# Self attention: high part of the turned rows straight from the scaling copy, low part from the same PSUM bank, and a wait in two steps

## Chip, cores, metric

One core of a Trainium2 chip. The metric is device time in microseconds (us) of one execution, as the median of several runs. The core has five engines with queues of their own that meet only at semaphores: TensorE (PE; PEld are its weight loads), VectorE (DVE), ScalarE (ACT), GpSimd (POOL) and SyncE (SP, which issues the transfers).

## What is computed

A chain of blocks over 32 sequences of 64 tokens with 256 features: gated cross attention, feed forward, a memory gate, a decoder layer with two sets of weights (self attention, cross attention, experts), gated attention and feed forward again. The change touches only the self attention. Tokens are either "vision" (`vm`) or "language" rows, and each kind has its own weights:

```
h   = rms_norm(x) * ln_in_w
qkv = where(vm, h @ v_qkv, h @ l_qkv)          # 256 -> 768
q, k = apply_rotary(q, k)                      # 16 heads of 16
p   = softmax(causal(q @ k.T / 4))
x   = x + where(vm, (p @ v) @ v_dense, (p @ v) @ l_dense)
```

## The kernel before

The eight stages run one after another, each with its own queues and semaphores. Self attention is stage 3. It goes over the 2048 tokens in eight blocks of 256 (`BLK`), each of two tiles of 128 tokens (`k` = 0, 1). The order of the work on every engine is written out by hand: a `head` for block 0, a `step(u)` that a hardware loop repeats for blocks 1 to 7, and a `tail` (line 131, `sweep`). All loads of the next stage's weights are small here and go through SyncE.

In a block, VectorE normalises the rows and writes two copies of them, one with only the vision rows kept (`xv`), one with only the others (`xo`), into `xn` (lines 337, 338). TensorE turns them by transposes (`Turned.transpose`, line 360) into two PSUM banks of `ring_x`, so that features lie on partitions; each bank holds two chunks of 128 features by 256 tokens. ScalarE scales each chunk by the norm's gain into `y` in SBUF (`Turned.scale`, line 373). VectorE then splits `y` (`Turned.split`): a cast to the rounded type gives the high part `xh` (line 399), a subtraction the low part `xl` (line 401); each is done once for `xv` and once for `xo`. Precise products are three matmuls of such parts (`three`, lines 408 to 410): high by high, low by high, high by low. The projection of queries and keys (`project_qk`, lines 1514 to 1522) runs over four chunks, 0 and 1 from `xv`, 2 and 3 from `xo`, 12 matmuls of 512 columns for each tile; before the first one TensorE waits until both splits of the block are counted in `split_done`.

TensorE works one block behind with the rest of the attention. Its order in `step(u)` is: projection of tile 0 (block u), transposes of the probabilities of tile 0 (block u-1, line 475), projection of tile 1, weighing of the values, probabilities of tile 1, rotated rows and values (block u), scores, at the end the turning of the rows of block u+1 (`turn_rows`) and the output projection of block u-1 (`project_out`). VectorE's order at the end of a step is: `less_top` for both tiles (row maximum, line 443, and subtraction, line 448), `turned.split` for block u+1, `sums` for tile 0 (lines 457, 459), `add_experts` (lines 1444, 1449), `sums` for tile 1. GpSimd multiplies the probabilities `p_e` by the inverse sums (`divide`, line 463); TensorE's transposes of line 475 wait for it. ScalarE does `exp` of tile 0, `turned.scale` for block u+1, `exp` of tile 1.

In the last step the rows of a block 8 that does not exist are turned and split too; its place in `x` is padding.

Of the kernel before, what the change touches and what calls it, by code (L numbers as in the profile page):

```python
# [23 lines left out]
ALU = mybir.AluOpType  # L24
# [101 lines left out]
def first(t):  # L126

    return isinstance(t, int) and t == 0
# [10 lines left out]
def f32(part):  # L139

    return part.bitcast(F32)
# [199 lines left out]
class Turned:  # L341
# [52 lines left out]
    def split(self, dve, t):  # L394
        n = len(self.jobs)
        for j, job in enumerate(self.jobs):
            part = slice(j * DC, (j + 1) * DC)
            dve.wait_ge(self.ring.empty_of(job), self.ring.drained(job, t))
            dve.tensor_copy(self.xh[:, part, :], self.y[:, part, :]).then_inc(self.high_done, 1)  # L399
            dve.wait_ge(self.high_done, n * t + j + 1)  # L400
            dve.tensor_tensor(self.xl[:, part, :], self.y[:, part, :], f32(self.xh[:, part, :]), ALU.subtract)\  # L401
               .then_inc(self.split_done, 1)


def three(pe, out, stationary, moving, start, stop):

    (sh, sl), (mh, ml) = stationary, moving
    pe.matmul(out, sh, mh, start=start, stop=False)  # L408
    pe.matmul(out, sh, ml, start=False, stop=False)  # L409
    return pe.matmul(out, sl, mh, start=False, stop=stop)  # L410
# [1046 lines left out]
def self_attention(core, n):  # L1457
# [3 lines left out]
    XC = 2 * DC  # L1461
    HD = D // HEADS
    xn = place("xn", [P, BT, 2, D])
    y = place("y", [P, XC, BLK])
    xh, xl = (place(s, [P, XC, BLK], F32R) for s in ("xh", "xl"))
    by_cos, by_sin, turned_qk = (place(s, [P, BT, 2 * D]) for s in ("by_cos", "by_sin", "turned_qk"))
    q = place("q", [P, DC, BLK])
# [8 lines left out]
    qkv = [w.rearrange("p (c m) -> p c m", c=XC) for w in core.weight(n, "qkv")]  # L1476
    dense = [w.rearrange("p (c m) -> p c m", c=DC) for w in core.weight(n, "dense")]
    norm = Norm(core, n, "experts", "eps6", xn, ring_x, "xo")
    turned = Turned(core, n, norm, ring_x, ["xv", "xo"], y, xh, xl, f"g{n}", None)
    soft = Softmax(core, n, place, ring2, ["pt01", "pt11"])  # L1480
    following = NextWeights(core, n + 1)
    probs = lambda c, s: 4 * (s // 2) + 2 * c + s % 2
# [3 lines left out]
    with nc.Block() as block:  # L1486
# [26 lines left out]
        def _(pe):  # L1513
            def project_qk(t, k):
                job = f"qk{k}"
                if k == 0:
                    pe.wait_ge(turned.split_done, 2 * t + 2)
                pe_wait_free(pe, ring1, job, t)
                for c in range(XC):
                    done = three(pe, psum[:, ring1.bank(job), :], [p[:, c, tile(k)] for p in (xh, xl)],  # L1520
                                 [w[:, c, 0:2 * D] for w in qkv], c == 0, c == XC - 1)
                done.then_inc(ring1.full_of(job), 1)
# [111 lines left out]
        @block.scalar  # L1634
        def _(act):
            def copy(job, full, dst, src, last=True):
                if full is not None:
                    act.wait_ge(ring1.full_of(job), full)
                done = act.activation(dst, src, ACT.Copy)
                if last:  # L1640
                    done.then_inc(ring1.empty_of(job), 1)

            def keep_qk(t, k):

                job = f"rt{k}"
                act.wait_ge(ring1.full_of(job), ring1.filled(job, t))
                act.activation(q[:, :, tile(k)], psum[:, ring1.bank(job), 0:D].rearrange("p (c t) -> p c t", c=DC), ACT.Copy,
                               scale=0.25).then_inc(ring1.empty_of(job), 1)
                src = psum[:, ring1.bank(job), D:2 * D].rearrange("p (c b j) -> p c b j", c=DC, b=2)
                for h in range(4):  # L1650
                    done = act.activation(keys[:, 2 * k:2 * k + 2, :, h, :].rearrange("p b c j -> p c b j"), src, ACT.Copy,
                                          scale=core.hm4[:, h:h + 1])
                done.then_inc(ring1.empty_of(job), 1)

            def keep_output(t, k):
                output_high(act, core, ring2, f"av{k}", oh[:, :, tile(k)],
                            psum[:, ring2.bank(f"av{k}"), 0:D].rearrange("p (c t) -> p c t", c=DC), out_high, t)

            def head():
                turned.scale(act, 0)  # L1660
                act.wait_ge(cleared, 1)
                for k in range(BT):
                    keep_qk(0, k)
                    keep_values(copy, 0, 0, k)
                soft.exp(act, 0, 0)
                turned.scale(act, 1)
                soft.exp(act, 0, 1)

            def step(u):
                keep_probabilities(act, core, ring2, pt, u - 1, 0)  # L1670
                keep_output(u - 1, 0)
                keep_probabilities(act, core, ring2, pt, u - 1, 1)
                keep_qk(u, 0)
                keep_values(copy, 0, u, 0)
                keep_output(u - 1, 1)
                keep_qk(u, 1)
                keep_values(copy, 0, u, 1)
                soft.exp(act, u, 0)
                turned.scale(act, u + 1)
                soft.exp(act, u, 1)  # L1680

            def tail():
                for k in range(BT):
                    keep_probabilities(act, core, ring2, pt, NB - 1, k)
                    keep_output(NB - 1, k)

            sweep(act, head, step, tail)

        @block.vector
        def _(dve):  # L1690
            def copy(job, full, dst, src, last=True):
                if full is not None:
                    dve.wait_ge(ring1.full_of(job), full)
                done = dve.tensor_copy(dst, src)
                if last:
                    done.then_inc(ring1.empty_of(job), 1)

            def rotate(t, k):

                heads, half = 2 * HEADS, HD // 2  # L1700
                job = f"qk{k}"
                src = psum[:, ring1.bank(job), :].rearrange("p (h d) -> p h d", h=heads)
                sin = by_sin[:, k, :].rearrange("p (h d) -> p h d", h=heads)
                dve.wait_ge(ring1.full_of(job), ring1.filled(job, t))
                if not first(t):
                    dve.wait_ge(rotated, BT * t - BT + k + 1)
                dve.tensor_tensor(by_cos[:, k, :].rearrange("p (h d) -> p h d", h=heads), src,
                                  wide(core.rope[:, 0:HD], 1, heads), ALU.mult)
                dve.tensor_tensor(sin[:, :, 0:half], src[:, :, half:HD], wide(core.rope[:, HD:HD + half], 1, heads), ALU.mult)
                dve.tensor_tensor(sin[:, :, half:HD], src[:, :, 0:half], wide(core.rope[:, HD + half:2 * HD], 1, heads), ALU.mult)\  # L1710
                   .then_inc(ring1.empty_of(job), 1)

            def outputs(t, k):
                output_low(dve, core, ring2, f"av{k}", ol[:, :, tile(k)],
                           psum[:, ring2.bank(f"av{k}"), 0:D].rearrange("p (c t) -> p c t", c=DC), oh[:, :, tile(k)], out_high,
                           BT * t + k + 1, t)

            def head():
                norm.stats(dve, 0)
                norm.normalise(dve, 0)  # L1720
                turned.split(dve, 0)
                for k in range(BT):
                    rotate(0, k)
                norm.stats(dve, 1)
                norm.normalise(dve, 1)
                dve.wait_ge(cleared, 1)
                keep_values(copy, 1, 0, 0)
                soft.less_top(dve, 0, 0)
                keep_values(copy, 1, 0, 1)
                soft.less_top(dve, 0, 1)  # L1730
                turned.split(dve, 1)
                for k in range(BT):
                    soft.sums(dve, 0, k)

            def step(u):
                rotate(u, 0)
                norm.stats(dve, u + 1)
                outputs(u - 1, 0)
                rotate(u, 1)
                keep_values(copy, 1, u, 0)  # L1740
                norm.normalise(dve, u + 1)
                outputs(u - 1, 1)
                soft.less_top(dve, u, 0)
                keep_values(copy, 1, u, 1)
                soft.less_top(dve, u, 1)
                turned.split(dve, u + 1)
                soft.sums(dve, u, 0)
                add_experts(dve, core, ring2, ("d0", "d1"), mixed, u - 1)
                soft.sums(dve, u, 1)

            def tail():
                for k in range(BT):
                    outputs(NB - 1, k)
                add_experts(dve, core, ring2, ("d0", "d1"), mixed, NB - 1)

            sweep(dve, head, step, tail)


# [514 lines left out]
```

## Time and profile before

| | us |
|---|---|
| three runs | 1342.18, 1342.28, 1342.47 |
| median | 1342.28 |
| the profiled execution | 1343.62 |
| its span, first to last instruction | 1341.7 |
| busy in the span: TensorE / VectorE / ScalarE / GpSimd | 1168.2 / 814.1 / 530.8 / 428.6 |

The profile is one execution; its own time is 1.3 us above the median of the runs. Busy time sums the durations of an engine's instructions. Matmuls overlap, so their start times tell more than their durations: the pitch is the distance between starts. A timeline row may stand for several equal instructions in a row ("x4" at the end); its duration is then that of the whole group. In brackets stands how long the engine was idle before the row, and which instruction's end released it. PEclk is the granted TensorE clock as a share of 2.4 GHz; 0.50 is 1.2 GHz.

### The profile page before, as it was taken

The numbers are of one execution on the slowest core, as the hardware profiler recorded it, in microseconds if no ns is written. First come the engines' busy times: TensorE is split into PE (matmuls) and PEld (weight loads), VectorE is DVE, ScalarE is ACT, GpSimd is POOL, SyncE is SP. The second block draws the span as 40 slices with busy tenths as digits, with TensorE's granted clock in tenths as the row PEclk, the third lists the DMA queues.
The fourth block names the chain that finished last, engine by engine and source line by source line (L and its number), as shares of the span: only waits on it lengthen the run. The fifth ranks groups of instructions, "written<-read, shape, count | busy, mean of one in ns | idle before, by whom it ended". The sixth has DMA issues, their size and how long they took to land. (4 is left out here: it accounts for less than half of the span.)

```text
span 1341.7 us, 33416 instructions
## 1 busy us (share of the span) xinstructions
PE 1168.2 (87%) x12944; PEld 1042.5 (78%) x12944; DVE 814.1 (61%) x1567; ACT 530.8 (40%) x1040; POOL 428.6 (32%) x575
## 2 busy tenths in 40 slices
PE   4999998899895788886566759999997999997998
PEld 4899998899784566664344548999997899996998
DVE  5554544566585687875799965445442645544665
ACT  3656654222441444543444431111112656563222
POOL 4443341111352324242354433333332433431000
PEclk7999999899997899997677769999998999998999
DMA  6131121000110000000101100000000311311000
GB/s 211 42 78 39 45 72 32 8 7 5 32 31 2 3 3 1 3 2 17 33 16 33 33 12 13 12 12 23 12 12 8 79 41 39 78 39 32 16 23 23
DMA packets 47926, 41.10 MB, mean 31 GB/s; under 512 B 3400, under 2 KB 41488, under 8 KB 47760
## 3 DMA queue, kind: packets, MB, share of 16 engines
q1 hardware_dynamic: 47648, 40.52, 10.7%
q8 instruction: 26, 0.43, 0.1%
q14 instruction: 12, 0.10, 0.0%
q10 hardware_dynamic: 240, 0.06, 0.0%
HBM read 21.69 MB, written 2.10 MB: 18 GB/s over the span
## 5 line engine op out<-in xcount | busy, mean ns | idle before, releaser
L408 PE MATMUL psum<-p_xh,w_h 128*128 128x256 f32 (+2 forms) x912 | 264.2, 290 | 25.7 <-DVE p_xl L401 19.1
L409 PE MATMUL psum<-p_xl,w_h 128*128 128x256 f32 (+2 forms) x912 | 261.6, 287 | 0.0
L410 PE MATMUL psum<-p_xh,w_l 128*128 128x256 f32 (+2 forms) x912 | 261.6, 287 | 0.0
L463 POOL TENSOR_TENSOR p_e<-p_e,p_inverse 128x1024 f32<-128x1024 f32 x64 | 121.8, 1904 | 285.2 <-DVE p_inverse L459 285.2
L408 PEld LDWEIGHTS psum<-p_xh,w_h 128*128 128x128 f32 (+2 forms) x912 | 173.6, 190 | 30.6 <-DVE p_xl L401 22.3
L409 PEld LDWEIGHTS psum<-p_xl,w_h 128*128 128x128 f32 (+2 forms) x912 | 174.0, 191 | 0.4
L410 PEld LDWEIGHTS psum<-p_xh,w_l 128*128 128x128 f32 (+2 forms) x912 | 174.1, 191 | 0.0
L443 DVE TENSOR_REDUCE p_top<-psum 128x16 f32<-128x1024 f32 x64 | 77.9, 1217 | 130.6 <-PE psum L809 128.8
L484 ACT ACTIVATE p_pt<-psum 128x512 f32<-128x512 f32 x128 | 72.2, 596 | 114.0 <-PE psum L475 113.7
L408 PE MATMUL psum<-w_h,p_hid_h 128*128 128x256 f32 (+1 forms) x352 | 111.7, 317 | 0.0
L409 PE MATMUL psum<-w_l,p_hid_h 128*128 128x256 f32 (+1 forms) x352 | 109.7, 312 | 0.0
L410 PE MATMUL psum<-w_h,p_hid_l 128*128 128x256 f32 (+1 forms) x352 | 109.6, 311 | 0.0
L475 PE MATMUL psum<-cols,p_e 128*128 128x128 f32 x512 | 83.0, 308 | 30.2 <-DVE p_ol L497 20.7
L475 PEld LDWEIGHTS psum<-cols,p_e 128*128 128x128 f32 x512 | 64.1, 157 | 49.0 <-DVE p_ol L497 21.4
L373 ACT ACTIVATE p_y<-psum,cols 128x256 f32<-128x256 f32 x154 | 69.1, 514 | 75.9 <-PE psum L360 74.9
L408 PE MATMUL psum<-w_h,p_oh 128*128 128x256 f32 (+1 forms) x304 | 97.1, 319 | 1.2 <-issue 1.2
L409 PE MATMUL psum<-w_l,p_oh 128*128 128x256 f32 (+1 forms) x304 | 91.3, 300 | 0.0
L410 PE MATMUL psum<-w_h,p_ol 128*128 128x256 f32 (+1 forms) x304 | 90.8, 299 | 0.0
L1106 ACT ACTIVATE p_hid<-psum 128x512 f32<-128x512 f32 x64 | 38.3, 599 | 131.1 <-PE psum L410 131.1
L2132 ACT ACTIVATE p_silu<-psum 114x256 f32<-114x256 f32 (+1 forms) x48 | 18.4, 384 | 173.0 <-PE psum L410 173.0
L453 ACT ACTIVATE p_e<-p_e 128x1024 f32<-128x1024 f32 x64 | 67.9, 1061 | 47.5 <-DVE p_e L448 47.3
L360 PE MATMUL psum<-cols,p_xn 128*128 128x128 f32 x308 | 50.5, 302 | 40.1 <-DVE p_xn L338 17.3
(196 smaller groups left out, 2871.5 us busy)
## 6 DMA issues: line engine op xcount, KB each, us to landing
p_vals<-p_staged SPq DMA_DIRECT2D x64, 256.0 KB, 4.0
w_raw<-in_w SPq DMA_DIRECT2D x24, 256.0 KB, 3.6
w_raw<-in_w SPq DMA_DIRECT2D x8, 536.0 KB, 3.5
w_raw<-in_w SPq DMA_DIRECT2D x8, 384.0 KB, 3.3
raw_w<-in_w SPq DMA_DIRECT2D x4, 512.0 KB, 7.4
out<-x SPq DMA_DIRECT2D x8, 256.0 KB, 2.1
x<-in_x SPq DMA_DIRECT2D x1, 1792.0 KB, 13.7
raw_w<-in_w SPq DMA_DIRECT2D x1, 1024.0 KB, 15.6
```

Source lines behind the costliest of these rows:

```text
L360: done = pe.transpose(c.psum[:, bank, (ch * BT + k) * P:(ch * BT + k + 1) * P], self.norm.xn[:, k, j, ch * P:(ch + 1) * P], c.col("ident"))
L373: done = act.activation(self.y[:, j * DC + ch, :], c.psum[:, self.ring.bank(job), ch * BLK:(ch + 1) * BLK], ACT.Identity, bias=bias, scale ...
L408: pe.matmul(out, sh, mh, start=start, stop=False)
L409: pe.matmul(out, sh, ml, start=False, stop=False)
L410: return pe.matmul(out, sl, mh, start=False, stop=stop)
L443: dve.tensor_reduce(self.top[:, k, :], self.scores(k), AX.X, ALU.max).then_inc(self.top_done, 1)
L453: act.activation(self.e[:, k], self.e[:, k], ACT.Exp).then_inc(self.exp_done, 1)
L463: pool.tensor_tensor(self.e[:, k], self.e[:, k], wide(self.inverse[:, k, :], 2, SEQ), ALU.mult)\
L475: done = pe.transpose(core.psum[:, ring.bank(job), q * P:(q + 1) * P], soft.e[:, k, 2 * pair:2 * pair + 2, :], core.col("ident"))
L484: act.activation(pt[:, k, 4 * i:4 * i + 4, :], core.psum[:, ring.bank(job), :], ACT.Copy)\
L1106: act.activation(hid[:, 2 * i:2 * i + 2, :], psum[:, ring.bank(job), :], ACT.Gelu).then_inc(ring.empty_of(job), 1)
L2132: act.activation(silu[0:size, f % 2, :], psum[0:size, ring_g.bank(job), 0:BLK], ACT.Silu).then_inc(silu_done, 1)
```

## The change

A class `Halved` replaces `Turned` in this stage alone. ScalarE's scaling copy writes `xh` itself, rounded, and `y` is gone (`high_of_bank`). VectorE makes `xl` from the PSUM bank: the chunk times the gain, minus `xh`, in one scalar-tensor-tensor step for each chunk (`low_of_bank`); only then the bank counts as empty. TensorE waits for these two counts one after the other, for `xv` before chunk 0 and for `xo` before chunk 2 of the first tile.

```
+class Halved(Turned):
+    def high_of_bank(self, act, t):
+        c = self.core
+        for j, job in enumerate(self.jobs):
+            act.wait_ge(self.ring.full_of(job), self.ring.filled(job, t))
+            if not first(t):
+                act.wait_ge(self.ring.empty_of(job), self.ring.drained(job, t - 1))
+            for ch in range(DC):
+                done = act.activation(self.xh[:, j * DC + ch, :], c.psum[:, self.ring.bank(job), ch * BLK:(ch + 1) * BLK], ACT.Copy,
+                                      scale=c.col(self.gain)[:, ch:ch + 1])
+            done.then_inc(self.high_done, 1)
+    def low_of_bank(self, dve, t):
+        c, n = self.core, len(self.jobs)
+        for j, job in enumerate(self.jobs):
+            dve.wait_ge(self.high_done, n * t + j + 1)
+            for ch in range(DC):
+                done = dve.scalar_tensor_tensor(self.xl[:, j * DC + ch, :], c.psum[:, self.ring.bank(job), ch * BLK:(ch + 1) * BLK],
+                                                c.col(self.gain)[:, ch:ch + 1], f32(self.xh[:, j * DC + ch, :]),
+                                                ALU.mult, ALU.subtract)
+            done.then_inc(self.ring.empty_of(job), 1)
...
-    turned = Turned(core, n, norm, ring_x, ["xv", "xo"], y, xh, xl, f"g{n}", None)
+    turned = Halved(core, n, norm, ring_x, ["xv", "xo"], None, xh, xl, f"g{n}", None)
...
-                if k == 0:
-                    pe.wait_ge(turned.split_done, 2 * t + 2)
                 pe_wait_free(pe, ring1, job, t)
                 for c in range(XC):
+                    if k == 0 and c % DC == 0:
+                        rows = "xv" if c == 0 else "xo"
+                        pe.wait_ge(ring_x.empty_of(rows), ring_x.drained(rows, t))
...
-                turned.scale(act, u + 1)
+                turned.high_of_bank(act, u + 1)
...
-                turned.split(dve, u + 1)
+                turned.low_of_bank(dve, u + 1)
```

In the listings below the names in brackets are the semaphores that an instruction waits for; semaphores are used again from stage to stage, so a name tells which one it is and not what it is for. Line numbers of the kernel after are 25 to 26 higher from line 405 on.

On VectorE, at the end of `step(u)`, from the second tile's maximum to the sums, before:

```order
L443 TENSOR_REDUCE p_top<-psum 128x16 [waits t0_high]
L447 REGISTER_ALU [waits t0_split]
L448 TENSOR_TENSOR p_e<-psum,p_top 128x1024 [waits ctx_kept]
L399 CAST p_xh<-p_y 128x512 [waits w0_landed0]
L401 TENSOR_TENSOR p_xl<-p_y,p_xh 128x512 [waits w0_pool_low]
L399 CAST p_xh<-p_y 128x512 [waits w0_landed1]
L401 TENSOR_TENSOR p_xl<-p_y,p_xh 128x512 [waits w0_pool_low]
L457 TENSOR_REDUCE p_total<-p_e 128x16 [waits s0_top]
```

and after:

```order
L469 TENSOR_REDUCE p_top<-psum 128x16 [waits t0_high]
L473 REGISTER_ALU [waits t0_split]
L474 TENSOR_TENSOR p_e<-psum,p_top 128x1024 [waits ctx_kept]
L425 SCALAR_TENSOR_TENSOR p_xl<-psum,cols,p_xh 128x256 [waits w0_pool_low]
L425 SCALAR_TENSOR_TENSOR p_xl<-psum,cols,p_xh 128x256
L425 SCALAR_TENSOR_TENSOR p_xl<-psum,cols,p_xh 128x256 [waits w0_pool_low]
L425 SCALAR_TENSOR_TENSOR p_xl<-psum,cols,p_xh 128x256
L483 TENSOR_REDUCE p_total<-p_e 128x16 [waits s0_top]
```

The split stays where it was, between `less_top` and the sums; four steps stand for four others, and `w0_pool_low` (here `high_done`) is now counted by ScalarE.

On TensorE, at the top of `step(u)`, the first projection, before:

```order
L416 REGISTER_ALU [waits blank]
L408 MATMUL psum<-w_h,p_xh 128x512 [waits x_landed]
L409 MATMUL psum<-w_l,p_xh 128x512
L410 MATMUL psum<-w_h,p_xl 128x512
L408 MATMUL psum<-w_h,p_xh 128x512
L409 MATMUL psum<-w_l,p_xh 128x512
L410 MATMUL psum<-w_h,p_xl 128x512
L408 MATMUL psum<-w_h,p_xh 128x512
```

and after:

```order
L1545 REGISTER_ALU [waits x_landed]
L434 MATMUL psum<-w_h,p_xh 128x512 [waits w0_landed0]
L435 MATMUL psum<-w_l,p_xh 128x512
L436 MATMUL psum<-w_h,p_xl 128x512
L434 MATMUL psum<-w_h,p_xh 128x512
L435 MATMUL psum<-w_l,p_xh 128x512
L436 MATMUL psum<-w_h,p_xl 128x512
L434 MATMUL psum<-w_h,p_xh 128x512 [waits w0_landed1]
```

The one wait for the whole split (`blank`) has become two, on the counts of the two banks of `ring_x` (`w0_landed0`, `w0_landed1`), the second one six matmuls into the projection.

## Rows read from the trace of the kernel before

**Rows 1.** Stage of self attention: stretch, length, busy time (count) of each engine, PEclk, DMA.

```profile
422.00:633.00 211.00, 169.37 (x1576) 127.54 (x1576) 152.05 (x309) 91.86 (x212) 68.03 (x85) 0.93 0.01 2
```

**Rows 2.** TensorE's waits from 424 to 625 us: total, times, longest.

```profile
PE psum L408 <- DVE p_xl L401: 14.5, 8, 4.0
...
PE psum L475 <- POOL p_e L463: 6.7, 7, 4.7
```

**Rows 3.** Timeline of TensorE at a boundary: start, duration, instruction, [idle before <- releaser].

```profile
476.73 0.40 PE L410 MATMUL psum<-w_h,p_ol 128*128 128x512 f32 x1
478.42 0.49 PE L408 MATMUL psum<-w_h,p_xh 128*128 128x512 f32 x1 [1.30 <-DVE p_xl L401]
...
481.09 0.40 PE L410 MATMUL psum<-w_h,p_xl 128*128 128x512 f32 x1
481.82 1.09 PE L475 MATMUL psum<-cols,p_e 128*128 128x128 f32 x8 [0.33 <-POOL p_e L463]
```

**Rows 4.** Timeline of VectorE at the same boundary.

```profile
476.08 0.42 DVE L399 CAST p_xh<-p_y 128x512 fp32r<-128x512 f32 x1
...
478.21 1.21 DVE L457 TENSOR_REDUCE p_total<-p_e 128x16 f32<-128x1024 f32 x1
...
480.06 0.88 DVE L1444 SCALAR_TENSOR_TENSOR x<-psum,not_vm,x 128x256 f32 x2 [0.36 <-issue]
480.85 0.87 DVE L1449 SCALAR_TENSOR_TENSOR x<-psum,vm,x 128x256 f32 x2
```

**Rows 5.** Timeline of GpSimd: the product in block 1 and at this boundary.

```profile
454.70 3.76 POOL L463 TENSOR_TENSOR p_e<-p_e,p_inverse 128x1024 f32<-128x1024 f32 x2 [10.71 <-DVE p_inverse L459]
...
479.78 1.91 POOL L463 TENSOR_TENSOR p_e<-p_e,p_inverse 128x1024 f32<-128x1024 f32 x1 [10.59 <-DVE p_inverse L459]
```

**Rows 6.** Timeline of VectorE ahead of the stage: scalar-tensor-tensor steps of 512 columns.

```profile
416.26 0.69 DVE L1394 SCALAR_TENSOR_TENSOR p_gc<-p_tanh_z,psum 128x512 f32<-128x512 f32 x1 [1.52 <-ACT p_tanh_z L1337]
416.99 0.69 DVE L1397 SCALAR_TENSOR_TENSOR p_fused<-p_gc,x 128x512 f32<-128x512 f32 x1
```

**Rows 7.** Timeline of ScalarE at the same boundary.

```profile
465.79 1.57 ACT L1651 ACTIVATE p_keys<-psum,hm 128x256 f32<-128x256 f32 x4
...
474.02 1.57 ACT L373 ACTIVATE p_y<-psum,cols 128x256 f32<-128x256 f32 x4
```

**Rows 8.** Timeline of TensorE in the last block.

```profile
619.15 1.52 PE L475 MATMUL psum<-cols,p_e 128*128 128x128 f32 x8 [4.70 <-POOL p_e L463]
```

**Rows 9.** Timelines of ScalarE, VectorE and TensorE in block 0.

```profile
428.16 1.69 ACT L373 ACTIVATE p_y<-psum,cols 128x256 f32<-128x256 f32 x4 [11.92 <-PE psum L360]
...
429.03 0.43 DVE L399 CAST p_xh<-p_y 128x512 fp32r<-128x512 f32 x1 [2.08 <-ACT p_y L373]
...
431.30 0.80 PE L408 MATMUL psum<-w_h,p_xh 128*128 128x512 f32 x1 [2.32 <-DVE p_xl L401]
```

**Rows 10.** Busy times in short stretches, columns as in rows 1; PEclk is the granted clock.

```profile
435.00:436.00 1.00, 1.00 (x5) 0.80 (x4) 0.00 (x0) 0.00 (x0) 0.00 (x0) 0.83 0.00 0
...
452.00:453.00 1.00, 0.00 (x0) 0.00 (x0) 0.97 (x3) 0.17 (x1) 0.00 (x0) 0.71 0.00 0
...
459.00:460.00 1.00, 1.00 (x9) 1.00 (x8) 1.00 (x3) 0.43 (x1) 0.00 (x0) 0.88 0.00 0
...
633.00:634.00 1.00, 0.75 (x4) 0.78 (x5) 0.75 (x2) 0.00 (x0) 0.00 (x0) 0.66 0.00 0
```

**Rows 11.** Timeline of TensorE at the boundary from block 0 to block 1.

```profile
448.26 1.09 PE L360 MATMUL psum<-cols,p_xn 128*128 128x128 f32 x8
453.34 0.79 PE L408 MATMUL psum<-w_h,p_xh 128*128 128x512 f32 x1 [3.98 <-DVE p_xl L401]
...
458.62 1.34 PE L475 MATMUL psum<-cols,p_e 128*128 128x128 f32 x8
```

**Rows 12.** Timeline of VectorE there.

```profile
451.00 0.42 DVE L399 CAST p_xh<-p_y 128x512 fp32r<-128x512 f32 x1
```

**Rows 13.** Timeline of TensorE at the start of the next stage.

```profile
633.25 0.48 PE L408 MATMUL psum<-ctx_t,w_h 128*128 128x256 f32 x1 [2.26 <-PEq L212]
```

More of the change, by code:

```diff
@@ L1463, in self_attention @@
     xn = place("xn", [P, BT, 2, D])
-    y = place("y", [P, XC, BLK])
     xh, xl = (place(s, [P, XC, BLK], F32R) for s in ("xh", "xl"))
@@ L1659, in head @@
             def head():
-                turned.scale(act, 0)
+                turned.high_of_bank(act, 0)
                 act.wait_ge(cleared, 1)
@@ L1665, in head @@
                 soft.exp(act, 0, 0)
-                turned.scale(act, 1)
+                turned.high_of_bank(act, 1)
                 soft.exp(act, 0, 1)
@@ L1720, in head @@
                 norm.normalise(dve, 0)
-                turned.split(dve, 0)
+                turned.low_of_bank(dve, 0)
                 for k in range(BT):
@@ L1730, in head @@
                 soft.less_top(dve, 0, 1)
-                turned.split(dve, 1)
+                turned.low_of_bank(dve, 1)
                 for k in range(BT):
```

## The prediction

> **What bounds the kernel now.** I read four views in this order: the busy time by stage, the waits of the stage that the diff touches, the order of time on each engine around one block boundary, and the granted clock in short stretches. Self attention is the stretch from 422 to 633 us: TensorE is busy for 169 of 211 us, VectorE for 152, ScalarE for 92, GpSimd for 68 [rows 1]. No engine fills it, so the time is set by a chain that goes from engine to engine. The reader should see where TensorE stands: eight times for `p_xl`, 14.5 us in all, and seven times for `p_e`, 6.7 us [rows 2].
>
> One boundary in the middle, at 476 us, stands for six of the same kind (blocks 2 to 7). TensorE ends the output projection of the block before at 476.73 + 0.40 = 477.13, stands still until 478.42, runs 12 matmuls of 512 columns at a pitch of 0.24 us (eleven steps from 478.42 to 481.09), ends them at 481.49, and stands again for 0.33 us, until 481.82, for the product on GpSimd that finishes the probabilities [rows 3]. VectorE has no gap in that time: from 476.08 it works through the split of the turned rows (a cast and a subtraction, twice), from 478.21 through the row sums [rows 4]. The product on GpSimd starts at 479.78, released by VectorE's reciprocal, takes 1.91 us, and TensorE starts 0.13 us after its end [rows 5]. So two of TensorE's pauses hang on the same VectorE queue, one behind the other: the split delays the projections, and the split together with the sums delays the product. That decides what a shorter or an earlier split is worth.
>
> **VectorE's split, in each block.** The four steps take 478.21 - 476.08 = 2.13 us from start to start of what follows [rows 4]. They become four scalar-tensor-tensor steps of 128x256, with one operand in PSUM. The trace has this very form in the same stage: the pair of line 1444, with a PSUM and an SBUF operand as here, starts 0.79 us before the pair of line 1449 [rows 4], so 0.395 us each. Four make 1.58 us; the split shrinks by **0.55 us**. Bounds: the same operation on 128x512 starts its follower after 0.73 us [rows 6], 0.365 for half of it, so four make 1.46 and 0.67 is saved; if none of the four overlapped with its neighbour, each would cost its whole 0.48 us (the pair's 0.88 less one pitch of 0.395), four 1.93, and 0.20 is saved. I take 0.55 because the rows of the same shape and operands give it. The step now also waits for nothing new: it starts when ScalarE has written the high part, and ScalarE's four copies, begun at 474.02, end at 475.59, half a microsecond ahead of VectorE [rows 7].
>
> The Trainium skill speaks against this part. Its page "VectorE: DVE Perf Modes", section "Rules for kernel authors", says to work straight on a matmul's output at the slow rate or to copy it to SBUF first where many operations follow; the section "Why PSUM operands drop a tier" adds that a PSUM operand costs the cast its doubled rate. By the page's table of op costs in its section on the errata (120 + 256 cycles from PSUM, 58 + columns from SBUF with the cast at double rate, 0.96 GHz) four steps are an estimated 1.57 us, as the rows have it, but the old four only 1.84 where the trace shows 2.13: a saving of 0.27 in place of 0.55, and a sum 2.0 us smaller. The measured 2.13 decides.
>
> **ScalarE's copy** has the same count, source and column scale as before, another target and Copy for Identity. The same function with a column scale runs in this stage beside it (line 1651, four in 1.57 us, the price of line 373 [rows 7]). Nothing added, and it hides under VectorE's softmax steps. Its new wait is on VectorE's reading of one block earlier, long past.
>
> **TensorE's wait in two steps.** It now needs `xv` before chunk 0 and `xo` only before chunk 2. In the middle block `xv` is ready at 476.08 + 0.395 + 0.48 + 0.13 = 477.09, so the projections start when the output projection ends, at 477.13, and `xo`, 0.79 us after `xv`, is ready at 477.88, before chunk 2 at about 478.5. The projections then start 1.29 us earlier and end at 480.20. But the product comes only 0.55 us earlier: 479.23 + 1.91 + 0.13 = 481.27. TensorE stands there 1.07 us instead of 0.33. **The stall moves from the `p_xl` wait to the `p_e` wait**, and the block gains 0.55, not 1.29. What follows (transposes, second projection, weighing, rotation, scores, softmax) starts from TensorE's transposes of the probabilities or from VectorE's sums, and both are 0.55 us early, so the gain stays. Six boundaries: 6 x 0.55 = 3.3 us.
>
> **The last block.** TensorE stands 4.70 us for the same product [rows 8]; ahead of it lies a split of rows that nobody projects. It ends 0.55 us earlier, all of it gained.
>
> **Block 0.** TensorE starts at 431.30, and nothing runs beside the turning: ScalarE copies from 428.16 to 429.85, VectorE's cast starts at 429.03 when two copies are there [rows 9]. After the change `xv` is ready at 429.03 + 0.395 + 0.48 + 0.13 = 430.04, `xo` long before chunk 2. TensorE starts 1.26 us earlier. Here it runs at 1.2 GHz until about 435.3, where the granted clock goes to 1.00 (0.83 on the mean from 435 to 436 [rows 10]), and a matmul takes 0.44 instead of 0.24, by the same 12 matmuls at 1.2 GHz in block 1 (5.28 us [rows 11]). If the clock rises as long after the start as before, 1.26 us is kept; if it rises at the same moment, the 1.26 us serve three matmuls, worth 0.70 us at the fast pitch. I take **1.0**.
>
> **Block 1.** There is no output projection yet, and the pause is 3.98 us, from 449.35 to 453.34 [rows 11]. The split starts at 451.00 [rows 12], so `xv` is ready at 452.01, 1.33 us earlier. The clock fell to 1.2 GHz in this pause, at about 452.4 (0.71 granted from 452 to 453), and rose at 459.2 [rows 10]; all 12 projections ran at that pitch and ended at 458.62 [rows 11]. If the clock does the same, 1.33 us is gained. If it stays up in the pause, now 2.65 us, the projections end at 452.0 + 2.8 = 454.8, and the product, 454.70 - 0.55 + 1.91 + 0.13 = 456.19 [rows 5], is what the transposes wait for: gain 458.62 - 456.19 = 2.43. The pause is shorter than the 3.1 us after which the clock fell here, but elsewhere it fell after 2.26 us (pause before 633.25, granted 0.66 just after) [rows 10, 13]. I take **2.1**, nearer to the upper end, because a TensorE that resumes earlier also gets its clock back earlier.
>
> **Sum.** 1.0 + 2.1 + 3.3 + 0.55 = 6.95 us. With the bounds (0.70 to 1.26, 1.33 to 2.43, seven times 0.20 to 0.67) it lies between 3.4 and 8.4. The profiled execution took 1343.62 us, 1.9 more than its span of 1341.7, and the median of the three runs is 1342.28; the chain is the same in both, so I subtract from the median: **1335.3 us**, between 1333.9 and 1338.9.
>
> **Rivals.**
> The whole pause goes. If the product were not next in line, the six middle blocks would gain 1.29 each: 1.0 + 2.1 + 7.7 + 0.55 = 11.4 us, 1330.9. For it: `p_xl` is by far the longest of the waits that repeat. Against it: already now TensorE stands 0.33 us for `p_e` right behind the projections. Chance 0.07.
> No overlap of the four steps. Each costs 0.48 us, seven times 0.20, together 4.3 to 4.5 us: 1337.9. For it: on line 1444 the output is plain fp32, here it is the rounded type, and the high part comes fresh from another engine. Chance 0.12.
> It does not do what it says: the second wait holds the first matmul as well, for instance because weights of later matmuls are loaded ahead. Then TensorE starts at 477.88, still ahead of the product; only blocks 0 and 1 lose, an estimated 0.8 and 0.2 us. 1336.3, chance 0.04.
> Slower: VectorE's step pays for reading PSUM and a tile that ScalarE has just written. It would decide from 0.64 us a step on: four then take 2.56, 0.43 more than the old four, seven times 3.0 us, which eats what blocks 0 and 1 gain. At the 0.69 us that a step of double width takes here [rows 6] the seven cost 4.4 us, blocks 0 and 1 still gain about 1.5, and the time is 1345.2. Against it stand the 0.48 us rows of this stage. Chance 0.04.
> Later stages meet the clock at another moment, since everything behind arrives some 7 us earlier; cross attention begins at 1.2 GHz (0.66 granted from 633 to 634, falling [rows 10]). One pause more or less there is worth about the 2 us that block 1's clock costs, in either sign: 1333 to 1338. Chance 0.05, beside the forecast's 0.68.
>
> **How the numbers follow.** The forecast, 0.68, is 1335.3. Its own bounds and the rivals without the first and the slower one lie between 1333 and 1338.9; I widen to **1332.8 to 1339.6** for the clock in block 1 and behind the stage. About 0.2% is what a measurement can tell from no change, 2.7 us, so faster means below 1339.6. Of the forecast and the rivals on its side 0.88 lies there; 0.08 stays within 0.2%, from the dear ends of the step and of the clock; 0.04 is the slower rival.
>
> **What would show it.** Right: in the six middle blocks the wait for the low part at the first projection is gone or under 0.1 us, and the wait for `p_e` has grown from 0.33 to about 1.1; the split takes about 1.6 us; block period shorter by 0.55; block 0's projections start 1.2 to 1.3 us earlier after the transposes. Wrong: a `p_e` wait that stays at 0.33 (then the whole pause went), steps that start more than 0.45 us apart, VectorE standing before the split for ScalarE, or a pause of TensorE in the middle of the first projection, before chunk 2.

## The result, and the profile after

| | us |
|---|---|
| kernel after, first six runs | 1328.57 to 1331.87, median 1330.99 |
| kernel before, the same number, three of them those ahead of the prediction | 1335.20 to 1342.47, median 1341.21 |
| ratio after to before, 95% interval | 0.9929, 0.9906 to 0.9952 |
| the profiled execution after, its span | 1330.62, 1328.7 |
| kernel after, all 24 runs of the study | 1328.57 to 1337.14, mean 1332.1 |
| kernel before, all 107 runs | 1334.53 to 1344.11, mean 1340.2 |
| difference of these means, 95% interval | 8.1 +- 1.0 |

The forecast was 1335.3, with a range from 1332.8. The first six runs lie below the range. A reader who stops here would say that the gain was half as large again as forecast, and that the rival "the whole pause goes" (1330.9) was right. The traces say otherwise.

The waits of TensorE in the stage, kernel after (from 421 to 621 us; total, times, longest), beside [rows 2]:

```profile
PE psum L501 <- POOL p_e L489: 11.3, 7, 4.1
...
PE psum L434 <- DVE p_xl L425: 3.6, 2, 2.6
```

The wait for the low part is left in blocks 0 and 1 alone; in the six middle blocks it is gone. The wait for the product has grown from 6.7 to 11.3 us. One boundary, TensorE's timeline after (start, duration, instruction, [idle before <- releaser]), beside [rows 3]:

```profile
467.16 0.39 PE L436 MATMUL psum<-w_h,p_ol 128*128 128x512 f32 x1
467.53 0.50 PE L434 MATMUL psum<-w_h,p_xh 128*128 128x512 f32 x1
...
471.79 1.09 PE L501 MATMUL psum<-cols,p_e 128*128 128x128 f32 x8 [1.20 <-POOL p_e L489]
```

The projections follow the output projection without a pause, and TensorE stands 1.20 us behind them instead of 0.33. VectorE's timeline of the kernel after at the same boundary, beside [rows 4]:

```profile
466.60 1.65 DVE L425 SCALAR_TENSOR_TENSOR p_xl<-psum,cols,p_xh 128x256 fp32r<-128x256 f32 x4
468.17 1.21 DVE L483 TENSOR_REDUCE p_total<-p_e 128x16 f32<-128x1024 f32 x1
```

ScalarE's timeline of the kernel after there, beside [rows 7]:

```profile
464.45 1.56 ACT L415 ACTIVATE p_xh<-psum,cols 128x256 fp32r<-128x256 f32 x4
```

GpSimd's timeline of the kernel after there, beside [rows 5]:

```profile
469.75 1.90 POOL L489 TENSOR_TENSOR p_e<-p_e,p_inverse 128x1024 f32<-128x1024 f32 x1 [10.04 <-DVE p_inverse L485]
```

The split takes 468.17 - 466.60 = 1.57 us from start to start (2.13 before), ScalarE is done at 466.01, ahead of it, and the product starts 1.58 us after the sums begin, as before. The next row of the same kind starts at 494.15, 22.36 us later, where the kernel before has 22.90:

```profile
494.15 1.09 PE L501 MATMUL psum<-cols,p_e 128*128 128x128 f32 x8 [1.19 <-POOL p_e L489]
```

**Where the rest came from.** The stage, measured from its first transposes to the first matmul of the next stage, took 633.25 - 427.00 = 206.25 us before and 620.01 - 421.06 = 198.95 us after: 7.30 us gained, where 6.95 were forecast. But the stage also begins 5.94 us earlier, and what lies ahead of it is the same code in both kernels. Behind it the two are equal: from 633.25 to the span's end of 1341.7 are 708.45 us, from 620.01 to 1328.7 are 708.69. So of the 13.0 us between the two profiled executions 7.3 are the stage's and nearly 6 come from stages that nobody touched. Two things differ there from execution to execution.

The first is TensorE's granted clock. The same 4 us near the start in two executions of the kernel before, by windows (busy time of PE, PEld, DVE, ACT, POOL; the column behind POOL is the granted clock). The first trace:

```profile
20.00:24.00 4.00, 3.78 (x16) 3.34 (x16) 1.92 (x7) 0.00 (x0) 1.97 (x6) 0.50 0.61 246
```

The kernel before again, e1:

```profile
20.00:24.00 4.00, 3.57 (x16) 3.03 (x16) 1.90 (x7) 0.19 (x1) 1.94 (x6) 1.00 0.59 240
```

The kernel after has 0.50 there in its first trace and 1.00 in e2. The same 16 matmuls ran at 1.2 GHz in one execution and at 2.4 GHz in another, of either kernel. The Trainium skill, page "TensorE: Matmul & The Clock Gate", section "Part 1: The HAM clock gate", says that the moment at which the clock is let up varies from run to run of one kernel; the traces agree (0.50 and 1.00 in the same 4 us). TensorE's busy time is almost the same in these rows, so they show the level of the clock and not what it costs.

The second is the pace of TensorE in the feed-forward stage, the second of the program, at the same clock. The same 600 matmuls of that stage, first trace of the kernel before:

```profile
261.33:331.84 70.51, 70.51 (x602) 70.51 (x601) 47.29 (x109) 19.84 (x36) 10.07 (x24) 1.00 0.02 6
```

First trace of the kernel after:

```profile
258.61:326.69 68.08, 68.08 (x603) 68.08 (x601) 47.29 (x109) 19.84 (x36) 10.07 (x24) 1.00 0.02 6
```

The other engines have the same busy time, TensorE never stands, the granted clock is 1.00 in both, and yet one takes 70.51 us and the other 68.08. Each of the 14 traces of this study has one of these two lengths, within 0.01 us: the longer in three of the four of the kernel before, in e4, e5 and e12, the shorter in e1, in all four of the kernel after and in e3, e6 and e9. So both paces occur with the old split and with the new. The feed-forward stage at the end has two paces as well, 500 matmuls in 58.77 us or in 56.73, also at 1.00 throughout; the first traces of both kernels have the longer one there, e1 and e2 the shorter. What sets the pace is not shown.

Of the 5.94 us, counted from matmul to same matmul in the two traces, 2.43 are this pace. The rest arises in stretches where the clock falls and rises at other moments in the two traces: 1.19 us in the first 222 us, 1.53 from there to 261, 0.79 behind 332. That those 3.5 us are the price of the clock is an inference from the place where they arise, not a test.

### The profile page after: what moved, and what is told of

It is laid out like the page before. It is cut to its first block and busy times, and to the rows that moved or that the text cites. A ratio compares the mean times of both kernels' runs of the same rounds, so it can differ in the third digit from the quotient of the medians.

```text
span 1328.7 us, 33423 instructions
## 1 busy us (share of the span) xinstructions
PE 1162.3 (87%) x12944; PEld 1036.0 (78%) x12944; DVE 810.3 (61%) x1567; ACT 530.5 (40%) x1040; POOL 428.7 (32%) x575
## 5 line engine op out<-in xcount | busy, mean ns | idle before, releaser
L474 DVE TENSOR_TENSOR p_e<-psum,p_top 128x1024 f32<-128x1024 f32 x64 | 78.4, 1225 | 10.0 <-DVE p_top L469 2.4
```

Source lines behind the costliest of these rows:

```text
L474: dve.tensor_tensor(self.e[:, k], self.scores(k), wide(self.top[:, k, :], 2, SEQ), ALU.subtract)\
```

## The experiments

Theory A: the change is worth about 7 us, and the rest of the measured difference is the clock in stages that it does not touch (of which the rows above bear out only a part). Theory B: the change is worth 10 us or more. Theory C: the product on GpSimd, behind VectorE's queue, sets the middle blocks. Theory D: TensorE's start of the projections sets them.

### The two kernels again (theory A against B)

No edit. The kernel before:

> The kernel before, unedited, timed as if it were a change. In the two traces on hand the code ahead of the changed stage, which is the same in both, took 427.00 us before and 421.06 after, and the stage itself 206.25 and 198.95 (from its first transposes to the next stage's first matmul). Theory A: the change is worth about 7.3 us, and the other 3 us or more of the measured difference are TensorE's clock, which rises at other moments from execution to execution in stages that nobody changed. Then this kernel's runs spread over some 5 us and more (1335 to 1343), its ratio to itself is within 0.3% of 1, and its trace shows the first transposes of the stage anywhere between 420 and 428 us, with a stage of 206 +- 1 us. Theory B: the kernel before takes 1342.3 +- 0.3 us as the three runs ahead of the prediction showed, and the change is worth 10 us or more. Then these runs lie within 1 us of 1342 and the first transposes come at 427 +- 0.5.

> The kernel before once more, for the spread of the stages that nobody changed. Theory A: stage 206.4 +- 0.5 us, first transposes of the stage anywhere between 420 and 430 us, runs from 1334 to 1344 us. Theory B2, by which the changed kernels also come earlier to the stage (421.1, 422.9 and 424.2 so far, against 427.0, 423.5 and 429.8 in kernels with the old split): first transposes between 426 and 430.

> The kernel before once more. Theory A: stage 206.2 +- 0.5 us, first transposes of the stage anywhere between 420 and 430 us, median of the runs 1339 to 1341.5.

The kernel after:

> The changed kernel, unedited, timed again. Theory A: ratio about 0.9945 (7.3 us), stage 199 +- 1 us, first transposes of the stage anywhere between 420 and 428. Theory B: ratio 0.991 to 0.993 (9.5 to 12 us), first transposes near 421 as in the first trace of this kernel.

> The changed kernel once more. Theory A: stage 198.9 +- 0.3 us, first transposes anywhere between 420 and 430 us, and over all runs a difference of 7.4 us, give or take 1.5. Theory B2: first transposes between 420 and 424.5, and a difference over all runs of more than 9 us.

> The changed kernel once more. Theory A: stage 198.9 +- 0.3 us, first transposes anywhere between 420 and 430 us, median 1330 to 1334, so that all runs together differ from those of the kernel before by 7.4 us, give or take 1.2.

Measured (first transposes and stage from the timelines of TensorE; runs of the kernel itself):

| run | first transposes at | stage | runs, median | ratio, interval |
|---|---|---|---|---|
| before, first trace | 427.00 | 206.25 | | |
| e1 before | 423.48 | 206.53 | 1334.77 to 1342.75, 1339.66 | 0.9996, 0.9981 to 1.0011 |
| e7 before | 427.34 | 205.82 | 1335.53 to 1343.26, 1340.07 | 0.9995, 0.9983 to 1.0007 |
| e10 before | 427.53 | 203.67 | 1336.33 to 1342.10, 1340.61 | 0.9995, 0.9983 to 1.0006 |
| after, first trace | 421.06 | 198.95 | 1328.57 to 1331.87, 1330.99 | 0.9929, 0.9906 to 0.9952 |
| e2 after | 422.87 | 198.89 | 1329.61 to 1336.34, 1331.11 | 0.9939, 0.9916 to 0.9961 |
| e8 after | 422.02 | 198.81 | 1328.63 to 1334.55, 1333.49 | 0.9947, 0.9930 to 0.9964 |
| e11 after | 424.06 | 198.76 | 1330.74 to 1337.14, 1333.22 | 0.9952, 0.9933 to 0.9971 |

Theory B fell: the kernel before does not take 1342.3 +- 0.3 us, its runs spread over almost 10 us. The stage of e10 missed the expected 206.2 +- 0.5; its middle blocks have the same period of 22.91 us, the 2.6 us are in block 1 and in the last block, where the clock falls and rises. From four traces each, the means of the stage are 205.6 and 198.9 us, 6.7 apart; the whole kernels differ by 8.1 +- 1.0. Theory B2, by which the kernel after also comes earlier to the stage, is not decided. All four traces of the kernel after fit it (421.06 to 424.06), and so do three of the kernel before. Of the variants below with the new split, e9 (420.60) and e3 (424.15) fit, e5 (426.56), e6 (427.25) and e12 (429.53) do not; e4, with the old split, came at 429.79. The nine traces with the new split have a mean of 424.2, the five with the old one 427.0: 2.8 us apart, 95% interval +- 3.2. The shorter pace ahead of the stage stands in seven of the nine and in one of the five. Against it, the difference over all runs of more than 9 us that B2 asked for did not come. The last 1 us between stage and total stays open.

### e12: the tiles at their old places

```
     xn = place("xn", [P, BT, 2, D])
+    place("y", [P, XC, BLK])
```

> The changed kernel with the place of y kept free in SBUF, so that every tile of the stage lies where it lay before the change. If the places of the tiles had a part in the gain (the difference of all runs, 8.4 us, is 1.1 more than the stage's own 7.3), this loses it: median 1 us above that of e11 and a stage that differs from 198.9. If not, stage 198.9 +- 0.3 us and the same median as e11 within 2 us.

Measured: stage 197.76 us, first transposes at 429.53, median 1334.24, ratio 0.9940 (0.9917 to 0.9962). The period is 22.35 as in the kernel after. The stage missed the expected 198.9 +- 0.3: it is 1.1 us shorter. Of that 0.92 us lie ahead of block 2: TensorE reaches the product of block 2 at 479.34 - 429.53 = 49.81 us after the first transposes, against 50.73. The granted clock goes to 1.00 some 6.0 us after the first transposes here (0.76 on the mean from 435 to 436 us) and 7.8 us after them in the kernel after. The median is 1.0 us above that of e11, within the expected 2, and the mean of the six runs 0.4 us below. So there is no sign that the places have a part in the gain, though six runs that spread over 8.5 us can't exclude 1 us.

### e3: one wait for both halves (C against D)

```
-                for c in range(XC):
-                    if k == 0 and c % DC == 0:
-                        rows = "xv" if c == 0 else "xo"
-                        pe.wait_ge(ring_x.empty_of(rows), ring_x.drained(rows, t))
+                if k == 0:
+                    for rows in ("xv", "xo"):
+                        pe.wait_ge(ring_x.empty_of(rows), ring_x.drained(rows, t))
+                for c in range(XC):
```

> The changed kernel with one part undone: TensorE waits for both banks before the first matmul of the projection. Theory C, by which the product on GpSimd sets the middle blocks: the block period stays at 22.36 us, the projections start 0.75 us later than in the changed kernel and the wait for the product falls from 1.19 to about 0.45; blocks 0 and 1 lose 0.5 to 2.7 us together, stage 199.5 to 201.5 us. Theory D, by which TensorE's start of the projections sets the block: the period grows by 0.75 us to 23.1, stage about 204.5 us.

TensorE's waits in the stage, e3:

```profile
PE psum L434 <- DVE p_xl L425: 10.4, 8, 3.5
PE psum L501 <- POOL p_e L489: 6.2, 7, 4.1
```

The wait for the low part is back in every block (0.84 us in the middle ones), the wait for the product is down to 0.35, and the period is 22.37, the same as with two waits. Stage 200.98, median 1331.93, ratio 0.9944 (0.9923 to 0.9966). Theory C holds. The wait in two steps gives the middle blocks nothing; its 2.1 us of the stage are all in blocks 0 and 1.

### e4: two waits on the old split (C against D)

```
-                if k == 0:
-                    pe.wait_ge(turned.split_done, 2 * t + 2)
                 pe_wait_free(pe, ring1, job, t)
                 for c in range(XC):
+                    if k == 0 and c % DC == 0:
+                        pe.wait_ge(turned.split_done, 2 * t + 1 + c // DC)
```

> The kernel before with the other part alone: the old copy into y and the old cast and subtraction, but TensorE waits for the first half of the split before chunk 0 and for the second before chunk 2. Theory C: the projections start 1.07 us earlier, but VectorE's sums and the product do not move, so the wait for the product grows from 0.33 to 1.4 us and the period stays at 22.90; only blocks 0 and 1 gain, 1.7 to 2.9 us together: stage 203.3 to 204.6 us, ratio about 0.998. Theory D: each block gains 1.07 us, stage about 197 us, ratio 0.993.

TensorE's waits in the stage, e4:

```profile
PE psum L475 <- POOL p_e L463: 13.6, 7, 4.7
...
PE psum L408 <- DVE p_xl L401: 5.6, 8, 2.8
```

The pause before the projections shrinks to 0.25 us, the one behind them grows to 1.49, and the period stays at 22.93. Stage 204.12, median 1338.12, ratio 0.9979 (0.9962 to 0.9995). Theory D falls again: 1.1 us taken from one wait in each of six blocks, and the block is no shorter.

### e5 and e9: VectorE longer behind the split

```
+    idle = place("idle", [P, 2, BLK])
...
+            def stay():
+                for i in range(2):
+                    dve.tensor_tensor(idle[:, i, :], core.col("bgate"), core.col("normw"), ALU.mult)
...
                 turned.low_of_bank(dve, u + 1)
+                stay()
```

The head has the same call behind `low_of_bank(dve, 1)`. In e9 `range(1)` stands for `range(2)`.

> The changed kernel with two idle VectorE steps (a product of two constant 128x256 columns into an unused tile) between the low part of the next block and the sums of tile 0. TensorE's projections do not depend on them. Theory C (VectorE's queue, then the product on GpSimd, set the middle blocks): about 0.66 us is added ahead of the sums, the product comes that much later, the period grows from 22.36 to about 23.0 and the wait for the product from 1.19 to 1.85 us, while the projections start as early as before after the output projection. Theory D (TensorE's start of the projections sets the block): the period stays at 22.36 to 22.5. By theory A the first transposes of the stage lie anywhere between 420 and 430 us.

> The changed kernel with one idle VectorE step after the low part, half of what e5 had. By theory C it adds 0.34 us ahead of the sums in each block: the wait for the product goes from 1.19 to 1.53 us. In e5, with a wait of 1.86 us, every second block was 1.6 us longer and ran its next matmuls at 1.2 GHz. If the clock still holds at 1.53 us, the period is 22.7 in all blocks and the stage about 201.3 us; if it falls as in e5, periods alternate between 22.7 and some 24 us and the stage is 204 to 207 us.

In e9 the wait is 1.53 us and the period 22.70 in all blocks, 0.34 more than in the kernel after, as theory C has it. Stage 202.45 (201.3 expected; most of the extra 1.1 us arises behind the product of the last block), median 1335.10, ratio 0.9963 (0.9947 to 0.9979). In e5 the wait is 1.86, but the periods alternate: 23.05, 24.62, 23.01, 24.63, 23.03, 24.60. Stage 209.12, 10.2 us more than in the kernel after, of which 8 x 0.67 = 5.4 are the idle steps; median 1342.96, ratio 1.0011 (0.9999 to 1.0024). Two neighbouring boundaries of e5 on TensorE's timeline:

```profile
478.42 1.83 PE L501 MATMUL psum<-cols,p_e 128*128 128x128 f32 x8 [1.87 <-POOL p_e L489]
...
503.04 1.09 PE L501 MATMUL psum<-cols,p_e 128*128 128x128 f32 x8 [1.85 <-POOL p_e L489]
```

The 8 us from each of them in e5, by windows (the granted clock behind POOL):

```profile
478.00:486.00 8.00, 7.20 (x61) 5.86 (x62) 4.68 (x13) 2.18 (x4) 3.42 (x3) 0.79 0.00 0
...
502.00:510.00 8.00, 6.42 (x66) 5.05 (x67) 5.96 (x16) 2.91 (x7) 4.31 (x4) 1.00 0.00 0
```

After a pause of the same length the clock fell to 1.2 GHz at one boundary and held at the next: the eight transposes take 1.83 us in the first row, 1.09 in the second, and each such block is 1.6 us longer. So two idle steps of a third of a microsecond ate the whole gain of the change, half of it through the clock. The pause that the change leaves (1.19) and that of e9 (1.53) never made it fall in the middle blocks.

### e6: the sums of tile 0 between the two halves

```
-                turned.low_of_bank(dve, u + 1)
-                soft.sums(dve, u, 0)
+                turned.low_of_bank(dve, u + 1, 0)
+                soft.sums(dve, u, 0)
+                turned.low_of_bank(dve, u + 1, 1)
```

The third argument picks `xv` or `xo`; the head is changed in the same way.

> The changed kernel with one thing moved on VectorE: the sums of tile 0 stand between the low part of xv and the low part of xo. Theory C: the product starts 0.79 us earlier (the two xo steps now follow the sums), the projections start as before, but chunk 2 has to wait for xo, which comes 1.49 us later, some 0.8 us; the projections end about 480.9 on the clock of the first trace's block and the transposes of the probabilities start right behind them: 0.3 to 0.5 us gained in each of the six middle blocks, 0.7 in the last, period 21.9 to 22.1, stage 195.5 to 197 us, ratio to the kernel before about 0.992. Theory D: the second wait of TensorE, in the middle of the projection, costs 0.8 us a block, period 23.1.

One boundary of e6 on TensorE:

```profile
474.11 0.51 PE L436 MATMUL psum<-w_h,p_xh 128*128 128x512 f32 x1
...
476.23 0.50 PE L436 MATMUL psum<-w_h,p_xh 128*128 128x512 f32 x1 [0.45 <-DVE p_xl L427]
...
477.73 1.04 PE L503 MATMUL psum<-cols,p_e 128*128 128x128 f32 x8
```

The second wait now holds TensorE for 0.45 us in the middle of the projection, and the transposes of the probabilities follow with no wait for the product. The period, from 476.23 to the same row at 497.88, is 21.65 (21.9 to 22.1 expected), the stage 195.23 (195.5 to 197 expected), 3.7 us less than in the kernel after. Median 1330.81, ratio 0.9928 (0.9913 to 0.9944); the kernel after in the same hour, e8, had 0.9947 (0.9930 to 0.9964). The stage is clearly shorter, the whole kernel's intervals overlap.

## Why the prediction was wrong, and where it was right

**The steps inside the stage held.** The split: 0.55 us forecast, 2.13 - 1.57 = 0.56 measured. The steps stand 0.39 us apart, as on line 1444 [rows 4]. The Trainium skill, page "VectorE: DVE Perf Modes", section "Rules for kernel authors", offers both forms, to work on the matmul's output in PSUM or to copy it to SBUF first where many operations follow; for the two passes of this split the first was the shorter. By the table in the page's section on the TRN2 errata the estimate for a new step (0.39 us) agrees, that for the old ones (1.84 us together) does not, and the saving is twice the estimated 0.27. The period: 0.55 forecast, 22.90 - 22.36 = 0.54 measured. The stall moved to the product as described, 1.19 us against 1.07 forecast. The last block: the pause went from 4.70 to 4.14, 0.56.

Block 0: TensorE started 1.34 us earlier after the first transposes (2.96 against 4.30; 1.26 forecast), at 1.2 GHz, and part of it was lost to the clock as described. The first row that follows both projections, the values' first matmul, on TensorE's timeline of the kernel before:

```profile
440.43 0.39 PE L408 MATMUL psum<-w_h,p_xh 128*128 128x256 f32 x1 [0.77 <-DVE p_by_sin L1710]
```

The same matmul in the kernel after:

```profile
433.52 0.39 PE L434 MATMUL psum<-w_h,p_xh 128*128 128x256 f32 x1 [0.77 <-DVE p_by_sin L1736]
```

13.43 us after the first transposes before, 12.46 after: 0.97 us kept, 1.0 forecast. That it fits so well is in part luck, because the clock rose 0.55 us earlier after the first transposes in this trace of the kernel after (7.80 against 8.35). In e7 and e8, where it rose at the same moment (7.7 us), the two matmuls stand at 13.14 and 12.43: 0.71 kept, the forecast's lower bound of 0.70. The stages of these two differ by 7.0 us. Block 1: TensorE resumed after a pause of 2.59 us with the clock still up, and the clock fell just behind (kernel after; the granted clock is 0.96, 0.50, 0.83 in these three, as in the columns above):

```profile
445.00:446.00 1.00, 0.98 (x4) 0.85 (x5) 1.00 (x3) 0.27 (x1) 0.00 (x0) 0.96 0.00 0
446.00:447.00 1.00, 1.00 (x4) 0.70 (x4) 0.96 (x2) 0.00 (x0) 0.00 (x0) 0.50 0.00 0
...
449.00:450.00 1.00, 1.00 (x7) 0.72 (x7) 0.23 (x1) 0.00 (x0) 1.00 (x2) 0.83 0.00 0
```

It came back at about 449.3, so that only some of the 12 matmuls ran slowly, and the transposes started 28.41 us after the first transposes instead of 31.62: 3.21, less the 0.97 of block 0, is 2.24, where 2.1 was forecast. The choice nearer to the upper end was right, and for the reason given: the clock did not hold through the projections, but it came back earlier, 28.3 us after the first transposes instead of 32.2.

**The step that failed** is the one in which the sum was taken from the median: "the chain is the same in both, so I subtract from the median". The three runs (1342.18, 1342.28, 1342.47) agreed to 0.3 us, and I read that as the kernel's time. It takes 1340.2 us on the mean of 107 runs, from 1334.5 to 1344.1; the three lay high in that spread, and why they agreed so closely is not shown. The range allowed 1 us for the clock in block 1 and behind the stage and nothing for what varies ahead of it, where the same code took anywhere from 420.6 to 429.8 us in the traces of this study. From the mean of all runs the same sum gives 1340.2 - 6.95 = 1333.3, against a measured mean of 1332.1. So of the 4.3 us between the forecast and the measured median of 1330.99, 2.1 are this base; 1.2 are the sum, 6.95 where all runs give 8.1 (the stage itself gives 6.7 to 7.3, the rest is open); and 1.1 are the first six runs of the kernel after, whose median lies that far below the mean of its 24. The profile of before held a part of the warning: the granted clock near the start of the program is 0.50 (the row above), and I weighed the clock for blocks 0 and 1 and for the next stage alone. The two paces of the feed-forward stages could not be seen in one trace.

**The rivals.** The whole pause did not go; that its time came out is chance. It does what it says: the second wait does not hold the first matmul (2.96 us in block 0, where one wait, e3, gives 3.90). The four steps overlap. The later stages did not move: from the next stage's first matmul to the end of the span the four traces of the kernel before take 705.6 to 708.6 us, those of the kernel after 705.9 to 708.7. The slower rival with a dear PSUM step did not come true; what would have eaten the gain is another one, that I had not listed: a pause 0.67 us longer than the one it leaves, at which the clock falls (e5).

## What to carry to other kernels

Shortening a wait is worth only what the next wait on the same queue leaves of it: with two waits behind one VectorE queue, the earlier start of the projections was worth nothing in the middle blocks, and the 0.55 us taken from the queue was worth all of it. Where the clock or the pace of untouched stages changes from execution to execution, judge a change by the length of its own stage in several traces, and take the base from many runs; a few that agree don't bound the spread. Before a change lengthens a pause of TensorE in a loop, add a little idle time on purpose and see whether the clock still holds.

## What the hardware showed that I had not expected

The same matmuls near the start of the program ran at a granted clock of 0.50 in some executions and 1.00 in others. At a granted clock of 1.00 throughout, the same 600 matmuls of a feed-forward stage took 70.5 us in some executions and 68.1 in others, with TensorE busy all the time; a single trace shows only one of the two. The spread of the kernel before, 1334.5 to 1344.1 us, is larger than the change. In a loop, TensorE's pauses of 1.19 and 1.53 us in 22.4 and 22.7 us left the clock at 1.00 in the middle blocks; with 1.86 us in 23.0 it fell in every second block, at 1.6 us each.
